# Graph attention sums: a ring of five buffers, stages begun in sections, the last two steps bank by bank

**Profiler page.** The page is one execution under the profiler, slowest core; times in us unless marked ns, Lnnn a source line. Parts: engine busy times, 40 slices in busy tenths (PEclk is TensorE's granted clock), DMA queues, the critical chain, the costliest instruction groups (busy, mean ns, idle before and its releaser), DMA issues. The chain is left out here.

```text
span 3825.6 us, 75706 instructions
## 1 busy us (share of the span) xinstructions
PE 3292.8 (86%) x32397; PEld 3024.5 (79%) x32397; DVE 2066.7 (54%) x2227; ACT 1710.5 (45%) x1989; POOL 231.7 (6%) x320
## 2 busy tenths in 40 slices
PE   3888877767549999696899999699999996899899
PEld 3568877767549999454899999689999996899676
DVE  6666557777741221552567767325667662566421
ACT  0544456666414334240355555215555552455332
POOL 1000000000002222001001001100001001000000
PEclk9879989888759999698899999899999998999889
DMA  3323354323046555401446655315656544544020
GB/s 112 57 34 50 50 105 113 93 76 85 26 150 220 185 183 179 99 1 53 116 137 170 168 145 152 90 55 156 159 147 172 146 135 109 155 140 132 6 58 27
DMA packets 176756, 424.92 MB, mean 111 GB/s; under 512 B 72469, under 2 KB 104990, under 8 KB 175052
## 3 DMA queue, kind: packets, MB, share of 16 engines
q1 hardware_dynamic: 159134, 383.68, 37.1%
q0 software_dynamic: 13904, 33.84, 2.9%
q10 hardware_dynamic: 3399, 2.76, 0.3%
HBM read 366.69 MB, written 53.50 MB: 110 GB/s over the span
## 5 line engine op out<-in xcount | busy, mean ns | idle before, releaser
L1887 PE MATMUL g1a_ps<-HX,g1a_x 125*125 125x129 f32 (+2 forms) x5200 | 574.9, 273 | 7.8 <-DVE g1a_x L1744 7.8
L1887 PE MATMUL g2a_ps<-HX,g2a_x 125*125 125x129 f32 (+2 forms) x5200 | 574.6, 273 | 7.8 <-DVE g2a_x L1744 7.8
L1887 PEld LDWEIGHTS g1a_ps<-HX,g1a_x 125*125 125x125 f32 x5200 | 574.8, 189 | 8.1 <-issue 8.1
L1887 PEld LDWEIGHTS g2a_ps<-HX,g2a_x 125*125 125x125 f32 x5200 | 574.5, 189 | 8.0 <-issue 8.0
L1887 PE MATMUL g0a_ps<-HX,g0a_x 125*64 125x65 f32 (+1 forms) x10000 | 345.7, 239 | 127.0 <-DVE g0a_x L1744 107.0
L1744 DVE SCALAR_TENSOR_TENSOR g1a_x<-g1a_x,g1a_flat,g1a_ct 125x3125 f32<-125x3125 f32 x100 | 347.3, 3475 | 189.3 <-ACT g1a_x L1805 189.3
L1744 DVE SCALAR_TENSOR_TENSOR g2a_x<-g2a_x,g2a_flat,g2a_ct 125x3125 f32<-125x3125 f32 x100 | 347.3, 3475 | 188.7 <-ACT g2a_x L1805 188.7
L1887 PEld LDWEIGHTS g0a_ps<-HX,g0a_x 125*64 125x64 f32 (+1 forms) x10000 | 339.1, 153 | 133.7 <-DVE g0a_x L1744 103.6
L1805 ACT ACTIVATE g1a_x<-g1a_grow,g1a_minus,g1a_steep 125x3125 f32<-125x3125 f32 x100 | 299.3, 2995 | 248.8 <-PE g1a_ps L1887 248.7
L1805 ACT ACTIVATE g2a_x<-g2a_grow,g2a_minus,g2a_steep 125x3125 f32<-125x3125 f32 x100 | 299.3, 2995 | 248.5 <-PE g2a_ps L1887 248.4
L1744 DVE SCALAR_TENSOR_TENSOR g0a_x<-g0a_x,g0a_flat,HX 125x3125 f32<-125x3125 f32 x100 | 341.8, 3471 | 106.9 <-ACT g0a_x L1805 106.8
(11 more groups left out here) (579 smaller groups left out, 3927.0 us busy)
## 6 DMA issues: line engine op xcount, KB each, us to landing
HX<-counted SPq DMA_DIRECT2D x100, 683.6 KB
g1a_ct<-counted SPq DMA_DIRECT2D x100, 683.6 KB
g2a_ct<-counted SPq DMA_DIRECT2D x100, 683.6 KB
moe_wa<-in_L_ffn_W SPq DMA_DIRECT2D x56, 1024.0 KB
counted<-HX SPq DMA_DIRECT2D x12, 1367.2 KB
HX<-counted SPq DMA_DIRECT2D x100, 79.3 KB
g1a_ct<-counted SPq DMA_DIRECT2D x100, 79.3 KB
g2a_ct<-counted SPq DMA_DIRECT2D x100, 79.3 KB
```

What stands on the lines that cost most here:

```text
L1887: done = nc.tensor.matmul(ps[64 * j:64 * j + b - a, c, col:col + f1 - f0], x[:, (step * J + j) % XR, t * R + a:t * R + b], HX[:, sb, gr * ...
```

**Starting point.**

- time, median of 3 runs: 3818.29 us (3815.91 to 3822.48)
- profiled execution: time: 3827.37 us
- profiled execution: span: 3825.6 us
- mean granted TensorE clock: 0.915
- PE (TensorE matmul) busy: 3292.8 us, 86%
- DVE (VectorE) busy: 2066.7 us, 54%
- ACT (ScalarE) busy: 1710.5 us, 45%
- g0a products, first and last start: 552.3 and 1016.6 us
- g1a products: 1864.4 and 2439.1 us
- g2a products: 2595.4 and 3169.8 us
- g3a products: 3275.4 and 3563.5 us

**Reference program.**

```python
def _gat(x, ei_src, ei_dst, W, a_src, a_dst, b, heads, out_ch, concat):
    h = (x @ W).reshape(n, heads, out_ch)
    al_s = jnp.einsum('nhc,hc->nh', h, a_src)
    al_d = jnp.einsum('nhc,hc->nh', h, a_dst)
    e = jax.nn.leaky_relu(al_s[src] + al_d[dst], 0.2)
    emax = jax.ops.segment_max(e, dst, num_segments=n)
    ee = jnp.exp(e - emax[dst])
    denom = jax.ops.segment_sum(ee, dst, num_segments=n)
    alpha = ee / (denom[dst] + 1e-16)
    out = jax.ops.segment_sum(h[src] * alpha[:, :, None], dst, num_segments=n)
    return out.reshape(n, heads * out_ch) + b
```

**Modification.** The ring of g0a gets five buffers instead of four (`XR` from `J + 2` to `2 * J + 1`; with J = 1 it is three in both). For the room, `y` is now kept only for ELU and `minus` takes the place of `near`. The first two units of a stage are raised, weighed and (where J is 1, in the first two steps, where it is 2, in the first) multiplied in three sections of 9, 8 and 8 blocks, and the sections of unit 0 are raised between the copies of the rows. The last two steps of a stage are multiplied together, bank by bank, once the second of them is weighed. In the last group of an ELU stage each exponential, but for the last two, follows the copy two banks after its own.

```diff
@@ -1617,7 +1617,7 @@
 
     S, G, F = g.heads, HX.shape[2], HX.shape[3] - 1
     J = 1 if F == P else 2
-    NS, NU, GR, XR, CR, YR = G // J * T, G * T, G // J, J + 2, 3 if spare is None else 4, 4 if g.out == "elu" else 2
+    NS, NU, GR, XR, CR, YR = G // J * T, G * T, G // J, 2 * J + 1, 3 if spare is None else 4, 4 if g.out == "elu" else 2
     W, per, CH = J * (F + 1), 3, 8
     parts = [(0, R)] if J == 1 else [(0, 64), (64, R)]
     tiles = [range(per * c, per * c + per if c < CH - 1 else T) for c in range(CH)]
@@ -1630,14 +1630,15 @@
         else:
             ct = spare.bitcast(BF16).rearrange("p (k n) -> p k n", k=CR)
         raw, rec = s.sb("raw", [R, J, T, F + 1]), s.sb("rec", [R, J, T])
-        y = s.sb("y", [R, YR, most, F])
         if g.out == "elu":
+            y = s.sb("y", [R, YR, most, F])
             low = s.sb("low", [R, 2, most, F])
         ends, least, both = s.sb("ends", [R, 2 * S]), s.sb("least", [R, S]), s.sb("both", [R, 2 * S])
         end, diag, middle = s.sb("end", [2 * S, 1]), s.sb("diag", [2 * S, 2 * S]), s.sb("middle", [R, S])
         wide, under = s.sb("wide", [1, S]), s.sb("under", [R, 1])
         near, far = s.sb("near", [R, S, T]), s.sb("far", [R, S, T])
-        steep, flat, minus = s.sb("steep", [R, S, T]), s.sb("flat", [R, S, T]), s.sb("minus", [R, S, T])
+        steep, flat = s.sb("steep", [R, S, T]), s.sb("flat", [R, S, T])
+        minus = near
         if S > 1:
             turned = s.sb("turned", [S * T, R])
         ps = s.ps("ps", 8)
@@ -1671,6 +1672,14 @@
                 found.append((T - 1, per * W - c * (F + 1), c, 0, F + 1))
             return found
 
+        def sections(n):
+
+            return [(a0, a0 + k) for a0, k, _, _ in GROUPS] if n < 2 else [(0, T)]
+
+        def upto(n, k=0):
+
+            return sum(len(sections(i)) for i in range(n)) + k + 1
+
         def row_bank(h, c):
             banks, width = GROUPS[c][2:]
             side = (h * NG + c) % 2
@@ -1689,7 +1698,7 @@
                     sp.dma_start(m.RW, turned[:]).then_inc(rows_kept, 16)
                     sp.wait_ge(rows_kept, 16)
                 if m_ >= CR:
-                    sp.wait_ge(weighed, (m_ - CR + 1) * J)
+                    sp.wait_ge(weighed, upto((m_ - CR + 1) * J) - 1)
                 h, j = (m_ // T + 1) * J + (m_ % T - CR) // 5, (m_ % T - CR) % 5
                 if CR <= m_ % T < CR + 5 * J and h < S:
                     sp.dma_start(grow[25 * j:25 * (j + 1), h, :], m.RW[h * T:(h + 1) * T].rearrange("t r -> (t r)").partition_broadcast(25)).then_inc(rows_in[h], 16)
@@ -1739,10 +1748,12 @@
             def weigh(n):
                 gr, sb, j = place(n)
                 h, step = head(gr, j), n // J
-                dve.wait_ge(risen, n + 1)
                 dve.wait_ge(ct_in[step % CR], 32 * (step // CR + 1))
-                nc.vector.scalar_tensor_tensor(out=x[:, n % XR, :], in0=x[:, n % XR, :], scalar=flat[:, h, sb:sb + 1], in1=ct[:, step % CR, :],
-                                               op0=ALU.add, op1=ALU.mult).then_inc(weighed, 1)
+                for k, (a, b) in enumerate(sections(n)):
+                    dve.wait_ge(risen, upto(n, k))
+                    part = x[:, n % XR, a * R:b * R]
+                    nc.vector.scalar_tensor_tensor(out=part, in0=part, scalar=flat[:, h, sb:sb + 1], in1=ct[:, step % CR, a * R:b * R],
+                                                   op0=ALU.add, op1=ALU.mult).then_inc(weighed, 1)
 
             def divide(gr, c, j):
                 n, t0, t1 = (gr * CH + c) * J + j, tiles[c][0], tiles[c][-1] + 1
@@ -1754,16 +1765,18 @@
                 if g.out == "plain":
                     nc.vector.tensor_tensor(OUT[:, t0:t1, cols], raw[:, j, t0:t1, 0:F], over, ALU.mult).then_inc(divided, 1)
                     return
-                yt = y[:, n % YR, 0:t1 - t0, :]
+                yt = y[:, n % YR, 0:t1 - t0, :] if g.out == "elu" else raw[:, j, t0:t1, 0:F]
                 if g.out == "elu" and n >= YR:
                     dve.wait_ge(y_out[n % YR], 32 * (n // YR))
-                nc.vector.tensor_tensor(yt, raw[:, j, t0:t1, 0:F], over, ALU.mult).then_inc(divided, 1)
-                nc.vector.drain()
+                done = nc.vector.tensor_tensor(yt, raw[:, j, t0:t1, 0:F], over, ALU.mult)
                 if g.out == "elu":
+                    done.then_inc(divided, 1)
+                    nc.vector.drain()
                     nc.vector.tensor_scalar(low[:, n % 2, 0:t1 - t0, :], yt, 0.0, None, ALU.min).then_inc(low_ready, 1)
                 else:
+                    nc.vector.drain()
                     xt = X[:, t0:t1, cols]
-                    nc.vector.scalar_tensor_tensor(out=xt, in0=yt, scalar=0.0, in1=xt, op0=ALU.max, op1=ALU.add)
+                    nc.vector.scalar_tensor_tensor(out=xt, in0=yt, scalar=0.0, in1=xt, op0=ALU.max, op1=ALU.add).then_inc(divided, 1)
 
             def elu(gr, c):
                 n, t0, t1 = gr * CH + c, tiles[c][0], tiles[c][-1] + 1
@@ -1793,6 +1806,12 @@
 
         @block.scalar
         def _(act):
+            def rise_part(n, a, b):
+                gr, sb, j = place(n)
+                h = head(gr, j)
+                nc.scalar.activation(x[:, n % XR, a * R:b * R], grow[:, h, a * R:b * R], ACT.Relu, bias=minus[:, h, sb:sb + 1],
+                                     scale=steep[:, h, sb:sb + 1]).then_inc(risen, 1)
+
             def rise(n):
                 gr, sb, j = place(n)
                 h = head(gr, j)
@@ -1802,7 +1821,8 @@
                     act.wait_ge(rows_in[h], 80)
                 elif j > 0 and n == j:
                     act.wait_ge(row_dve, j * NG)
-                nc.scalar.activation(x[:, n % XR, :], grow[:, h, :], ACT.Relu, bias=minus[:, h, sb:sb + 1], scale=steep[:, h, sb:sb + 1]).then_inc(risen, 1)
+                for a, b in sections(n):
+                    rise_part(n, a, b)
 
             def move(gr, c):
                 if gr > 0 and c == 0:
@@ -1836,16 +1856,19 @@
             for c in range(NG):
                 act.wait_ge(spread, c + 1)
                 nc.scalar.activation(row_cols(0, c), row_bank(0, c), ACT.Copy).then_inc(row_act, 1)
-            nc.scalar.drain()
-            for n in range(NU + XR + CH):
+                nc.scalar.drain()
+                rise_part(0, *sections(0)[c])
+            for n in range(1, NU + XR + CH):
                 if n < NU:
                     rise(n)
                 for gr in range(GR):
                     if n == last(gr) + XR - J:
                         for c in range(CH):
                             move(gr, c)
+                            if g.out == "elu" and gr == GR - 1 and c > 1:
+                                lower(gr, c - 2)
                     c = n - last(gr) - XR
-                    if g.out == "elu" and 0 <= c < CH:
+                    if g.out == "elu" and (0 if gr < GR - 1 else CH - 2) <= c < CH:
                         lower(gr, c)
 
         @block.tensor
@@ -1874,22 +1897,47 @@
                 pe.wait_ge(row_dve, (J - 1) * NG)
             if S > 1:
                 pe.wait_ge(rows_ready, 1)
-            for step in range(NS):
+            def product(step, i, j, c, t, col, k, f0, f1):
                 gr, sb = step // T, step % T
-                pe.wait_ge(weighed, (step + 1) * J)
+                a, b = parts[k]
+                col += k * (F + 1)
+                return nc.tensor.matmul(ps[64 * j:64 * j + b - a, c, col:col + f1 - f0], x[:, (step * J + j) % XR, t * R + a:t * R + b],
+                                        HX[:, sb, gr * J + j, f0:f1], start=(sb == 0 and i == 0), stop=(sb == T - 1), skip_group_check=True)
+
+            for step in range(2 // J):
+                for q in range(NG):
+                    a0, a1 = sections(0)[q]
+                    pe.wait_ge(weighed, upto(step * J + J - 1, q))
+                    for c in range(CH):
+                        for i, piece in enumerate(pieces(c)):
+                            if a0 * R < piece[0] * R + R <= a1 * R:
+                                for j in range(J):
+                                    done = product(step, i, j, c, *piece)
+                done.then_inc(multiplied, 1)
+            for step in range(2 // J, NS - 2):
+                gr, sb = step // T, step % T
+                pe.wait_ge(weighed, upto(step * J + J - 1))
                 for c in range(CH):
                     if sb == 0 and gr > 0:
                         pe.wait_ge(moved, (gr - 1) * CH + c + 1)
-                    for i, (t, col, k, f0, f1) in enumerate(pieces(c)):
-                        a, b = parts[k]
-                        col += k * (F + 1)
+                    for i, piece in enumerate(pieces(c)):
                         for j in range(J):
-                            done = nc.tensor.matmul(ps[64 * j:64 * j + b - a, c, col:col + f1 - f0], x[:, (step * J + j) % XR, t * R + a:t * R + b],
```

(13 more changed lines are left out.)

**Forecast.** The prediction took g0a's ring of four buffers as its bound. Savings of 87 us in g0a, 15 at the starts, 1 at g0a's start and 10 at the ends sum to 113: 3818 - 113 = 3705 us, range 3686 to 3737.

**Outcome.** The edit saved 2.6% of the run time.

The changed kernel takes 3719.72 us (median of 4 runs, 3714.48 to 3723.56) against 3818.26 us for the kernel before (3815.91 to 3822.48): 98.5 us less, a ratio of 0.974 with a 95% interval of 0.9722 to 0.9757. The forecast was 3705 us in a range of 3686 to 3737.

| stage, from its first operation to its last | before | after | less |
|---|---|---|---|
| g0a | 498.7 us | 425.4 us | 73.3 |
| g1a | 605.8 | 594.3 | 11.5 |
| g2a | 604.7 | 593.6 | 11.1 |
| g3a | 306.8 | 302.4 | 4.4 |

A forecast was written before the change was run, and what follows sets the result against it.

The forecast's parts named there:

- the ring of four bounded g0a: In g0a no engine is full; both units of a step wait for the step two before; g0a saves 87 us.
- The 6.8 us read for 200 products: In g0a, TensorE's time for a step's 200 products, from 359 products in 12.31 us in the profile before.
- VectorE then sets a step of 6.9 to 7.1 us: In g0a with five buffers, waits would allow 6.6 us a step, so VectorE bounds the loop at 6.9 to 7.1.
- 40 x 2.05 is 82 us: In g0a, some 40 of the 50 steps are in the loop and save 2.05 us each, 82 us.
- the change of groups gives 5 us: At g0a's group change one more unit is ready before the copies, worth about 5 us.
- the starts give 5 us in each of g1a, g2a and g3a: With sections, TensorE starts just after the row copies: 5 us saved in each of the three stages, 15 in all.
- g0a's start gives 1 us: At the start of g0a, 1 us saved.
- the ends give 10 us: At the ends of stages, 7 us saved, twice, less 1 us in each stage: 10 us.
- the feared wait for the last unit: At each stage's end TensorE waits for the last unit: 1 us lost, or 6.4 us in the strongest case against.
- the clock rises: The granted clock should rise with the shorter gaps; no size given.

**Why the prediction was right in direction and 15 us too hopeful.**

**That the ring of four bounded g0a: right.** The forecast was 87 us for five buffers. With the ring alone g0a fell from 498.7 to 412.6 us, by 86.1, and the kernel from 3821.3 to 3739.6. This is the main cause of the measured 98.5 us. With four buffers both units of a step wait for TensorE to finish the step two before, and a step took 9.05 us while no engine needed more than 6.9 for it. With five, only the second unit waits so. The 6.8 us read for 200 products were those of the first steps, at a granted clock of 0.85 (552 to 566 us); at a granted clock of 1.00 (the 2.4 GHz level) they take 5.97 us. How much of the gain came through the higher clock was not separated.

**That VectorE then sets a step of 6.9 to 7.1 us: right for undisturbed steps, wrong for the mean; this is the step that failed.** "40 x 2.05 is 82 us" counted every step at full pace. Undisturbed steps came 6.77 us apart, but with the whole change the first 25 took 7.6 us each, which is 36 us saved in them where 2.05 each would be 51. Those 15 us are the whole shortfall of the sum: g0a brought 73.3 us in all where 87 had been forecast (with 1 us won at its start and 1 lost at its end), and the three other attention stages brought 27.0 where 26 had been. What was missing is a cost that the long steps before had hidden: TensorE reads its instructions in packets of 256, 128 products, which is less than one step of 200, and it stands still when the next packet is late. The transfer of a packet started some 1.1 us (the median in g0a) after TensorE began on the packet before and took 1.2 us, and where TensorE had stopped it ran on 1.2 to 1.9 us after the landing. By an estimate from these that is 3.5 to 4.2 us, and the 128 products of a packet take 3.9 us: there is hardly anything to spare. In g0a it stood still for 19 us before and 37 us after. The stops grow with other traffic, which makes the transfers start later. Without the ten loads of rows in the first ten steps the wait was 21 us, these steps took 7.25 us in place of 8.5, their instruction packets started 1.6 us after TensorE began on the one before in place of 2.8, and the kernel took 3705.4 us in place of 3719.7. Issued ten steps later, the loads took the slow steps with them (7.4 us in the first ten steps, 8.6 in the next). The stops were in the profile before, as 19.2 us of "issue" in the waits of g0a, and the prediction did not ask what they would do once nothing else held TensorE back.

**That the change of groups gives 5 us: too much.** TensorE's waits there, for the copies of banks and then for the next unit, make step 26 start 19.4 us after step 25 in the kernel before (797.9 - 778.5) and 16.0 us in the changed one (758.0 - 742.0), 3.4 us less.

**That the starts give 5 us in each of g1a, g2a and g3a: right.** From the first operation of the stage to the first product it was 18.4, 17.3 and 16.5 us and is 12.8, 12.4 and 11.7: 15.3 us in all against 15. **That g0a's start gives 1 us: right and worthless.** Its first product starts 0.6 us earlier in the stage, but the sections between the copies make the second unit's weigh end 1.5 us later than with the ring alone.

**That the ends give 10 us: right for the ELU stages.** From the start of the last product to VectorE's last maximum it was 12.7 us in g1a and 12.9 in g2a, and is 6.8 and 6.2; the feared wait for the last unit, put at 1 us a stage, was under 1 us in each. For g0a 1 us of loss had been forecast, and it came out larger: TensorE waited 5.7 us for the last unit, after the first bank of the step before. There the divisions, 16 us of VectorE, set the end, and the joint steps hand over the first bank later: from the start of the third step from the end to the last division it takes 34.1 us, and 32.2 with the ring alone, so 1.9 us are lost. Outside g0a the savings less those of the starts leave 11.7 us for the ends, against a forecast of 11.

**That the clock rises: right.** From 650 to 730 us the granted clock is 1.00, where it was 0.84 to 0.91, and of these 80 us TensorE was busy for 69 in place of 60. That the shorter gaps raised it is the likely reading; no run varied the gaps alone.

**What stays open.** With all but the ring the kernel saved 28.3 us, with the ring alone 81.7, and with both 98.5, not 110. The missing 11 us are hardly more than the noise of three savings of 6 us either way. As far as they are real they lie in g0a, where the wait for instructions was 37 us against 28.5 with the ring alone. Taking the sections out of g0a (3723.0 us), or these and the joint steps (3718.3 us), did not bring them back; with the latter, g0a is built as with the ring alone and still took 423.3 us against 412.6 in the profiled executions. So most of the 11 us can be a difference between executions of like code. Their instruction packets started later (2.5 us after TensorE began on the packet before, against 2.1, in the first ten steps); why was not found. Single runs of the changed kernel and of these two spread over 9 to 17 us, where those of the kernel before spread over 7 to 8 and those with the ring alone over 4.

**What to carry to other kernels.**

Compare, for each engine in a loop, its busy time for a step with the time between steps. Where all fall short, write down which earlier step frees each buffer; one more buffer was worth a quarter of a step here (9.05 to 6.77 us), in a stage where no engine was full. Then ask what the wait had hidden: look for idle time put down to "issue", count the instructions of a step against a packet of 256, and try to keep other loads out of the stretch where TensorE runs through packets fastest. Starts in sections and ends bank by bank brought 27 us in the three stages of layer 1, and nothing in g0a, where VectorE's divisions set the end.

**What the runs showed of the hardware.**

TensorE with 400 instructions a step of 6.77 us, 64 bytes each, takes 3.8 KB of instructions a microsecond. It stopped up to 3.7 us at the end of a packet, though the instruction queue had only 1.4% of the DMA engines' time and the transfer of a packet took 1.2 us in the kernel before, the changed one and the one without the loads of rows: what counts is when the transfer starts, as a rule (by the median) 1.1 us after TensorE has begun on the packet before, and up to 4.8 us. g1a takes 104 such instructions in a step of 5.75 us, 18 a microsecond where g0a takes 59; there TensorE was busy with products for 574.9 us of a stage whose first and last products start 574.7 us apart, so TensorE does not stop there for instructions.
